# VectorE's order at the end of each Runge-Kutta stage: part, filler and q of one half of the features, then part and q of the other

## The chip, the cores and the metric

The program runs on all 8 cores of one Trainium2 chip. Every core takes 8 of the 64 sequences of the batch, and the cores exchange nothing. The metric is device time in microseconds (us) of the slowest core, taken as the median of several runs. TensorE multiplies matrices, VectorE (DVE in the profile), ScalarE (ACT) and GpSimd (POOL) do elementwise work, and SyncE starts the transfers. Every engine goes through its own list of instructions in the order in which it was written and waits on semaphores for the others.

## What is computed

Two recurrences run over 64 time steps. The first is a GRU cell, and its output is added to the input x; the sum drives the second, a FitzHugh-Nagumo oscillator that is stepped with a classical Runge-Kutta scheme of four stages. The output is that sum plus the trace of q.

```python
def cell(h, x):                       # 64 steps, h starts at cond
    gi, gh = x @ W_ih + b_ih, h @ W_hh + b_hh
    r, z = sigmoid(i_r + h_r), sigmoid(i_z + h_z)
    n = tanh(i_n + r * h_n)
    return (1 - z) * n + z * h

def _derivative(q, p, drive, coupling, bias):
    dq = q - q**3 / 3 - p + drive + tanh(q) @ coupling.T + bias
    dp = 0.08 * (q + 0.7 - 0.8 * p)
    return dq, dp
# per step: four derivatives, each at a state made from the one before;
# q and p are clipped to +-20 at the end of the step
```

Shapes: x is 64 x 64 x 512, cond 64 x 512, W_ih and W_hh 512 x 1536, the coupling 512 x 512.

## The kernel before

**Layout.** The 512 features lie on 128 partitions in 4 blocks, and a core's 8 sequences are the columns. A state is therefore a tile of 128 x 32 numbers, and half of its features, two blocks, are 128 x 16. "First half" below is features 0 to 255, "second half" 256 to 511. Products run in fp16 with both factors split into a high and a low part.

**One time step.** Step t has the four stages n = 4t to 4t + 3 of the oscillator and, between them, the GRU cell of step t + 1. In each stage

- ScalarE (`tanh`, line 409) takes tanh of q twice for each half: once rounded into the fp16 operand `mov`, once in fp32 into `t32`. The first half comes first.
- VectorE (`low_tanh`, line 674) writes the low part of that operand, `t32` less `mov`, for each half.
- TensorE (`stage`, line 268) makes 32 products: 16 with the low weights (8 of them with the first half of `mov`, then 8 with the second), then 16 with the high weights, which also want the low parts. Of these the first 8 complete the sums of the first half of the features in the bank `cur[.][0]`, the last 8 the second half in `cur[.][1]`, and `cur_sum` is raised after each.
- VectorE meanwhile makes `sq` (q squared), `v` (the cubic) and `base` over all 32 columns (`square`, `cubic`, `add_base`, lines 685 to 699). As soon as the sums are there it makes, for each half, `part` = low column of the sums + `base` (`add_low`, line 708) and the next `q` = high column + `part` (`next_q`, line 717). After the fourth stage q goes to `qraw`, and `clip_q` makes the first q of the next step from it.

The next stage's tanh of a half wants that half of q only, while `sq` wants both halves.

**What covers what.** TensorE has the GRU's sums to do while q and tanh are made: 32 products each for the reset gate behind stage 0, for the update gate behind stage 1, and for the candidate behind stage 3. Behind stage 2 stands nothing, except that in 12 of the 64 steps a row of late input products (`late_input_row`, 12 matmuls of 256 columns) stands there. GpSimd does the slow sums: `zs`, terms of `lin`, `rhn`, `npre`, `hmn`, the residual sum `x` when a new h is there, and the output `y` when q is clipped.

**Order.** It is written by hand: VectorE's list is the loop `for t in range(T)` at line 774 and following. Between the instructions of the chain stand single ones of the GRU and of the slow sums, here called fillers: `add_term` (`lin`), `reset_low` to `state_side_high` (`r0`, `hn0`, `r1`, `hn1`), `update_low` and `update_high` (`z0`, `z1`), `keep` and `new_h` (`zd`, `h`), `drive` (`E`), `next_z` (`z`) and `first_sum` (`w`). Nothing reorders them.

Of the kernel before, what the change touches and what calls it, by code (L numbers as in the profile page):

```python
# [49 lines left out]
def gru_fhn(nc, x, cond, w_ih, w_hh, vecs_in, coupling, out):  # L50
# [37 lines left out]
    def term(s, i):  # L88

        return TIMES[s] * (H[s][i] - (H[0][0] if i == 0 else 0))  # L90
# [12 lines left out]
    with ctx:  # L103
# [75 lines left out]
        def flat(t):  # L179
            return t[:, :, :].rearrange("p k b -> p (k b)")  # L180
# [414 lines left out]
        def _(dve):  # L595
            def stt(o, a, k, b, op0=ALU.mult, op1=ALU.add):
                return nc.vector.scalar_tensor_tensor(out=o, in0=a, scalar=k, in1=b, op0=op0, op1=op1)  # L597

            def axpy(o, a, k, b):

                return stt(flat(o), flat(a), k, flat(b))

            def columns(b, part, n=KC, first=0):

                return b[:, first * SLOT:(first + n) * SLOT].rearrange("p (k c) -> p k c", c=SLOT)[:, :, (HI, LO)[part]]
# [5 lines left out]
            def low_h(g):  # L611
                dve.wait_ge(hhi_done, g + 1)
                low(hmov[:, :, LO], h[:, :, :], H_SCALE, hmov[:, :, HI], hlo_done)

            def reset_low(g):

                dve.wait_ge(rn_sum, g + 1)
                stt(r0[:, :, :], columns(rn_b, 1), GRU_INV, gate_cols(ROW_R, KC, g)).then_inc(r0_done, 1)

            def reset_high(g):  # L620

                dve.wait_ge(r0_done, g + 1)
                stt(r1[:, :, :], columns(rn_b, 0), GRU_INV, r0[:, :, :]).then_inc(r1_done, 1)

            def state_side_low(g):

                stt(hn0[:, :, :], columns(rn_b, 1, KC, KC), GRU_INV, hn_bias[:, :, :]).then_inc(hn0_done, 1)

            def state_side_high(g):
                dve.wait_ge(hn0_done, g + 1)  # L630
                stt(hn1[:, :, :], columns(rn_b, 0, KC, KC), GRU_INV, hn0[:, :, :]).then_inc(hn1_done, 1)

            def update_low(g):
                dve.wait_ge(z_sum, g + 1)
                stt(z0[:, :, :], columns(z_b, 1), GRU_INV, gate_cols(ROW_Z, KC, g)).then_inc(z0_done, 1)

            def update_high(g):
                dve.wait_ge(z0_done, g + 1)
                stt(z1[:, :, :], columns(z_b, 0), GRU_INV, z0[:, :, :]).then_inc(z1_done, 1)

            def keep(g):
                dve.wait_ge(zg_done, g + 1)
                dve.wait_ge(hmn_done, g + 1)
                nc.vector.tensor_tensor(flat(zd), flat(zg), flat(hmn), ALU.mult).then_inc(zd_done, 1)
# [19 lines left out]
            def add_term(t, s, i):  # L664

                if i == 0:
                    first = (None, w1, w1x2, w1d3)[s]
                    dve.wait_ge((None, w1_done, w1x2_done, w1d3_done)[s], t + 1)
                    axpy(lin[s], z, term(s, 0), first).then_inc(lin_done[s], 1)
                else:  # L670
                    dve.wait_ge(lin_done[s], (s + 1) * t + i)
                    axpy(lin[s], q[i - 1], term(s, i), lin[s]).then_inc(lin_done[s], 1)

            def low_tanh(n, hf):
                k0, k1 = HALVES[hf]
                dve.wait_ge(t32_done, 2 * n + hf + 1)
                nc.vector.tensor_tensor(mov[n % 2][:, k0:k1, LO], t32[:, k0:k1, :], mov[n % 2][:, k0:k1, HI],  # L677
                                        ALU.subtract).then_inc(tl_done, 1)

            def clip_q(t):  # L680

                dve.wait_ge(q_done, 8 * t)
                nc.vector.tensor_scalar(flat(q[0]), flat(qraw), -CLAMP, CLAMP, ALU.max, ALU.min).then_inc(clip_done, 1)

            def square(n):
                s = n % 4
                if s == 0:
                    dve.wait_ge(clip_done, n // 4 + 1)
                else:
                    dve.wait_ge(q_done, 2 * n)  # L690
                nc.vector.tensor_tensor(flat(sq), flat(q[s]), flat(q[s]), ALU.mult).then_inc(sq_done, 1)  # L691

            def cubic(n):

                s = n % 4
                dve.wait_ge(sq_done, n + 1)
                stt(flat(v), flat(sq), LINEAR[s] / CUBE[s], flat(q[s]), ALU.subtract, ALU.mult).then_inc(v_done, 1)

            def add_base(t, s):
                n = 4 * t + s  # L700
                dve.wait_ge(v_done, n + 1)
                if s == 0:
                    dve.wait_ge(w1_done, t + 1)
                else:
                    dve.wait_ge(lin_done[s], (s + 1) * (t + 1))
                axpy(base, v, -CUBE[s], lin[s]).then_inc(base_done, 1)

            def add_low(n, hf):
                k0, k1 = HALVES[hf]
                if hf == 0 and n % 4 == 0:  # L710
                    dve.wait_ge(base_done, n + 1)
                dve.wait_ge(cur_sum, 2 * n + hf + 1)
                if hf == 0 and n % 4 > 0:
                    dve.wait_ge(base_done, n + 1)
                stt(part[:, k0:k1, :], columns(cur[n % 2][hf], 1, k1 - k0), C_OUT[n % 4], base[:, k0:k1, :]).then_inc(part_done, 1)

            def next_q(n, hf):
                k0, k1 = HALVES[hf]
                o = q[n % 4 + 1] if n % 4 < 3 else qraw
                dve.wait_ge(part_done, 2 * n + hf + 1)  # L720
                stt(o[:, k0:k1, :], columns(cur[n % 2][hf], 0, k1 - k0), C_OUT[n % 4], part[:, k0:k1, :]).then_inc(q_done, 1)

            def next_z(t):
                dve.wait_ge(zs_done, 4 * t)
                nc.vector.tensor_scalar(flat(z), flat(zs), Z_LOW, Z_HIGH, ALU.max, ALU.min).then_inc(z_done, 1)
# [51 lines left out]
            for t in range(T):  # L777
                more = t + 1 < T
                n = 4 * t

                if t > 0:
                    clip_q(t)
                low_tanh(n, 0)
                square(n)
                low_tanh(n, 1)
                cubic(n)
                add_base(t, 0)
                add_term(t, 1, 0)
                add_low(n, 0)
                add_low(n, 1)  # L790
                next_q(n, 0)
                next_q(n, 1)
                add_term(t, 1, 1)

                square(n + 1)
                low_tanh(n + 1, 0)
                cubic(n + 1)
                low_tanh(n + 1, 1)
                add_base(t, 1)
                if more:  # L800
                    if t + 1 == HALF_T:
                        dve.wait_ge(gi_done, ITEMS + MG)
                    reset_low(t + 1)
                    state_side_low(t + 1)
                    reset_high(t + 1)
                add_low(n + 1, 0)
                if more:
                    state_side_high(t + 1)
                add_low(n + 1, 1)
                next_q(n + 1, 0)  # L810
                next_q(n + 1, 1)
                add_term(t, 2, 2)

                square(n + 2)
                low_tanh(n + 2, 0)
                cubic(n + 2)
                low_tanh(n + 2, 1)
                if more:
                    update_low(t + 1)
                add_base(t, 2)  # L820
                if more:
                    update_high(t + 1)
                add_low(n + 2, 0)
                add_term(t, 3, 3)
                add_low(n + 2, 1)
                next_q(n + 2, 0)
                if more:
                    keep(t + 1)
                next_q(n + 2, 1)

                if more:
                    new_h(t + 1)
                square(n + 3)
                low_tanh(n + 3, 0)
                cubic(n + 3)
                low_tanh(n + 3, 1)
                if t + 2 < T:
                    low_h(t + 2)
                add_base(t, 3)
                if more:  # L840
                    drive(t + 1)
                add_low(n + 3, 0)
                if more:
                    next_z(t + 1)
                add_low(n + 3, 1)
                next_q(n + 3, 0)
                next_q(n + 3, 1)
                if more:
                    first_sum(t + 1)
# [35 lines left out]
```

## Time and profile before

| what | value |
|---|---|
| time, median of 3 runs | 475.14 us (473.65 to 475.43) |
| the profiled execution: its time | 473.93 us |
| its slowest core, first to last instruction | 472.1 us (the eight: 468.6 to 472.1) |
| VectorE busy | 429.8 us, 91% of the span, 3429 instructions |
| TensorE busy, matmuls | 412.0 us, 87%, 14624 matmuls |
| ScalarE, GpSimd busy | 296.7 us and 221.6 us |
| from one stage 3 to the next without late input products | 6.48 us (305.72 to 312.20) |

Busy time of an instruction counts from its start to its end, and two instructions of one engine may overlap. In the timeline a row is a start, a duration, the engine, line, operation, output and inputs; an "x2" is two instructions in a row, merged, whose duration spans both. Lines are those of helpers, so that 597 stands for many VectorE instructions and one tells them apart by the tile. "mov" of VectorE is the low part, "mov" of ScalarE the high part. The step read closely runs from 299.24 to 305.72 us and into the next; all steps from about 240 us on look the same to within 0.01 us.

### The profile page before, as it was taken

The numbers are of one execution on the slowest core, as the hardware profiler recorded it, in microseconds if no ns is written. First come the engines' busy times: TensorE is split into PE (matmuls) and PEld (weight loads), VectorE is DVE, ScalarE is ACT, GpSimd is POOL, SyncE is SP. The second block draws the span as 40 slices with busy tenths as digits, with TensorE's granted clock in tenths as the row PEclk, the third lists the DMA queues.
The fourth block names the chain that finished last, engine by engine and source line by source line (L and its number), as shares of the span: only waits on it lengthen the run. The fifth ranks groups of instructions, "written<-read, shape, count | busy, mean of one in ns | idle before, by whom it ended". The sixth has DMA issues, their size and how long they took to land.

```text
span 472.1 us, 37247 instructions; the slowest of 8 cores (468.6 to 472.1 us)
## 1 busy us (share of the span) xinstructions
PE 412.0 (87%) x14624; PEld 400.2 (85%) x14624; DVE 429.8 (91%) x3429; ACT 296.7 (63%) x2039; POOL 221.6 (47%) x914
## 2 busy tenths in 40 slices
PE   0776969999999999999889888899888898888894
PEld 0676868999999999999889888889888898888894
DVE  2677986999999999999999999999999999999996
ACT  3675554666666666666666666666666666666663
POOL 0002663554455444544555454555454555455553
PEclk9997798999999999999999999999999999999996
DMA  6970000000000000000000000000000000000000
GB/s 149 327 240 3 6 3 3 1 13 1 1 1 1 13 1 1 1 13 1 3 5 1 13 1 1 1 13 1 1 2 0 13 1 1 1 13 1 1 1 13
DMA packets 5835, 10.21 MB, mean 22 GB/s; under 512 B 896, under 2 KB 1920, under 8 KB 5760
## 3 DMA queue, kind: packets, MB, share of 16 engines
q1 hardware_dynamic: 5760, 9.47, 6.8%
q14 instruction: 60, 0.49, 0.4%
q8 instruction: 15, 0.25, 0.2%
HBM read 8.42 MB, written 1.05 MB: 20 GB/s over the span
## 4 chain that ended last, share of the span: by engine, by line
PE 73%; DVE 16%; ACT 4%; issue 3%; DMA 2%; SPq 1%; POOL 1%; POOLq 0%; DVEq 0%
PE cur L275 39%; PE rn_b L249 10%; PE rn_b L251 10%; PE x_b L227 5%; DVE part L597 4%; DVE q L597 3%; PE z_b L251 3%; PE z_b L249 3%; ACT mov L417 3%; PE cur L227 2%; DMA wih_raw<-in_w_ih 2%; DVE mov L677 2%; DVE lin L597 2%; DVE z L597 1%; DVE base L597 1%
## 5 line engine op out<-in xcount | busy, mean ns | idle before, releaser
L275 PE MATMUL cur<-mov,cpl_lo 128*128 128x32 f16 x4096 | 143.6, 177 | 36.1 <-ACT mov L417 33.2
L275 PEld LDWEIGHTS cur<-mov,cpl_lo 128*128 128x128 f16 x4096 | 122.7, 96 | 42.2 <-ACT mov L417 38.7
L275 PE MATMUL cur<-mov,cpl_hi 128*128 128x32 f16 x4096 | 147.1, 177 | 0.9 <-DVE mov L677 0.9
L275 PEld LDWEIGHTS cur<-mov,cpl_hi 128*128 128x128 f16 x4096 | 126.0, 96 | 1.6 <-DVE mov L677 1.3
L249 PE MATMUL rn_b<-hmov,whh_lo 128*128 128x32 f16 x2048 | 118.6, 176 | 0.0
L251 PE MATMUL rn_b<-hmov,whh_hi 128*128 128x32 f16 x2048 | 118.6, 176 | 0.0
L417 ACT ACTIVATE mov<-q 128x16 f16<-128x16 f32 x384 | 80.3, 209 | 50.9 <-DVE q L597 46.2
L249 PEld LDWEIGHTS rn_b<-hmov,whh_lo 128*128 128x128 f16 x2048 | 108.5, 96 | 0.0
L251 PEld LDWEIGHTS rn_b<-hmov,whh_hi 128*128 128x128 f16 x2048 | 108.4, 95 | 0.0
L597 DVE SCALAR_TENSOR_TENSOR part<-cur,base 128x16 f32<-128x16 f32 x512 | 86.4, 174 | 11.8 <-PE cur L275 11.2
L677 DVE TENSOR_TENSOR mov<-t,mov 128x16 f16<-128x16 f32 x512 | 90.8, 177 | 5.9
L501 POOL TENSOR_TENSOR zs<-zs,zterm 128x32 f32<-128x32 f32 x192 | 48.2, 251 | 65.3 <-ACT zterm L375 65.3
L418 ACT ACTIVATE t<-q 128x16 f32<-128x16 f32 x384 | 77.2, 201 | 0.0
L249 PE MATMUL z_b<-hmov,whh_lo 128*128 128x32 f16 x1024 | 59.5, 177 | 0.0
L251 PE MATMUL z_b<-hmov,whh_hi 128*128 128x32 f16 x1024 | 59.5, 177 | 0.0
L417 ACT ACTIVATE mov<-qraw 128x16 f16<-128x16 f32 x128 | 26.8, 209 | 51.4 <-DVE qraw L597 51.4
L597 DVE SCALAR_TENSOR_TENSOR q<-cur,part 128x16 f32<-128x16 f32 x384 | 58.9, 169 | 0.0
L249 PEld LDWEIGHTS z_b<-hmov,whh_lo 128*128 128x128 f16 x1024 | 54.4, 96 | 0.0
L251 PEld LDWEIGHTS z_b<-hmov,whh_hi 128*128 128x128 f16 x1024 | 54.3, 95 | 0.0
L501 POOL TENSOR_TENSOR lin<-lin,lin_term 128x32 f32<-128x32 f32 x192 | 47.9, 249 | 9.7 <-DVE hn L597 0.4
L597 DVE SCALAR_TENSOR_TENSOR v<-sq,q 128x32 f32<-128x32 f32 x256 | 51.4, 201 | 0.0
L691 DVE TENSOR_TENSOR sq<-q 128x32 f32<-128x32 f32 x256 | 51.3, 200 | 0.0
(78 smaller groups left out, 804.0 us busy)
## 6 DMA issues: line engine op xcount, KB each, us to landing
wih_raw<-in_w_ih SPq DMA_DIRECT2D x12, 256.0 KB, 8.5
whh_raw<-in_w_hh SPq DMA_DIRECT2D x12, 256.0 KB, 8.8
xr<-in_x SPq DMA_DIRECT2D x2, 512.0 KB, 9.8
cpl_raw<-in_coupling SPq DMA_DIRECT2D x4, 256.0 KB, 12.0
out<-y SPq DMA_DIRECT2D x8, 128.0 KB, 2.0
vecs<-in_vecs SPq DMA_DIRECT2D x1, 14.0 KB, 1.8
h<-in_cond SPq DMA_DIRECT2D x1, 16.0 KB, 7.3
```

Source lines behind the costliest of these rows:

```text
L227: last = nc.tensor.matmul(out_cols, wp, xp, start=start and k == e == 0, stop=False, skip_group_check=True)
L249: nc.tensor.matmul(slot[:, WITH_LOW_WEIGHTS], whh[1][:, k, m * P:(m + 1) * P], hmov[:, k, WITH_LOW_WEIGHTS], start=first and i == k == 0, ...
L251: last = nc.tensor.matmul(slot[:, WITH_HIGH_WEIGHTS], whh[0][:, k, m * P:(m + 1) * P], hmov[:, k, WITH_HIGH_WEIGHTS], start=False, stop=Fa ...
L275: return nc.tensor.matmul(slot[:, cols], wp[:, k, m * P:(m + 1) * P], t[:, k, cols], start=start, stop=False, skip_group_check=True)
L417: nc.scalar.activation(mov[n % 2][:, k0:k1, HI], src[:, k0:k1, :], ACT.Tanh).then_inc(th_done, 1)
L418: nc.scalar.activation(t32[:, k0:k1, :], src[:, k0:k1, :], ACT.Tanh).then_inc(t32_done, 1)
L501: return nc.gpsimd.tensor_tensor(flat(o), flat(a), flat(b), op)
L597: return nc.vector.scalar_tensor_tensor(out=o, in0=a, scalar=k, in1=b, op0=op0, op1=op1)
L677: nc.vector.tensor_tensor(mov[n % 2][:, k0:k1, LO], t32[:, k0:k1, :], mov[n % 2][:, k0:k1, HI], ALU.subtract).then_inc(tl_done, 1)
L691: nc.vector.tensor_tensor(flat(sq), flat(q[s]), flat(q[s]), ALU.mult).then_inc(sq_done, 1)
```

## The change

In each of the four stages VectorE's second `part` and first `q` change places, so that the first half's q no longer stands behind the second half's part. In stage 0 the filler `add_term(t, 1, 0)` also moves from ahead of the first `part` to behind it. No instruction is added or taken away, and no other engine's list changes.

```diff
                 add_base(t, 0)
+                add_low(n, 0)
                 add_term(t, 1, 0)
-                add_low(n, 0)
+                next_q(n, 0)
                 add_low(n, 1)
-                next_q(n, 0)
                 next_q(n, 1)
                 add_term(t, 1, 1)
...
                 add_low(n + 1, 0)
                 if more:
                     state_side_high(t + 1)
+                next_q(n + 1, 0)
                 add_low(n + 1, 1)
-                next_q(n + 1, 0)
                 next_q(n + 1, 1)
...
                 add_low(n + 2, 0)
                 add_term(t, 3, 3)
+                next_q(n + 2, 0)
                 add_low(n + 2, 1)
-                next_q(n + 2, 0)
                 if more:
                     keep(t + 1)
                 next_q(n + 2, 1)
...
                 add_low(n + 3, 0)
                 if more:
                     next_z(t + 1)
+                next_q(n + 3, 0)
                 add_low(n + 3, 1)
-                next_q(n + 3, 0)
                 next_q(n + 3, 1)
```

VectorE at the end of stage 0 and the beginning of stage 1, before (`cur00` and `cur01` are the sums of the first and the second half, `q2` the state for stage 1):

```order
L597 SCALAR_TENSOR_TENSOR base<-v,w1 128x32
L597 SCALAR_TENSOR_TENSOR lin2<-z,w1 128x32
L597 SCALAR_TENSOR_TENSOR part<-cur00,base 128x16
L597 SCALAR_TENSOR_TENSOR part<-cur01,base 128x16
L597 SCALAR_TENSOR_TENSOR q2<-cur00,part 128x16
L597 SCALAR_TENSOR_TENSOR q2<-cur01,part 128x16
L597 SCALAR_TENSOR_TENSOR lin2<-q1,lin2 128x32
L691 TENSOR_TENSOR sq<-q2 128x32
```

The same place in the changed kernel:

```order
L597 SCALAR_TENSOR_TENSOR base<-v,w1 128x32
L597 SCALAR_TENSOR_TENSOR part<-cur00,base 128x16
L597 SCALAR_TENSOR_TENSOR lin2<-z,w1 128x32
L597 SCALAR_TENSOR_TENSOR q2<-cur00,part 128x16
L597 SCALAR_TENSOR_TENSOR part<-cur01,base 128x16
L597 SCALAR_TENSOR_TENSOR q2<-cur01,part 128x16
L597 SCALAR_TENSOR_TENSOR lin2<-q1,lin2 128x32
L691 TENSOR_TENSOR sq<-q2 128x32
```

The second half's part now stands directly ahead of the q that is made from it.

VectorE from the end of stage 2 into stage 3, before (`q4` is the state for stage 3, `zd` and `h` end the GRU cell):

```order
L597 SCALAR_TENSOR_TENSOR part<-cur00,base 128x16
L597 SCALAR_TENSOR_TENSOR lin4<-q3,lin4 128x32
L597 SCALAR_TENSOR_TENSOR part<-cur01,base 128x16
L597 SCALAR_TENSOR_TENSOR q4<-cur00,part 128x16
L644 TENSOR_TENSOR zd<-zg,hmn 128x32
L597 SCALAR_TENSOR_TENSOR q4<-cur01,part 128x16
L650 TENSOR_TENSOR h<-zd,n_gate 128x32
L691 TENSOR_TENSOR sq<-q4 128x32
```

The same place in the changed kernel:

```order
L597 SCALAR_TENSOR_TENSOR part<-cur00,base 128x16
L597 SCALAR_TENSOR_TENSOR lin4<-q3,lin4 128x32
L597 SCALAR_TENSOR_TENSOR q4<-cur00,part 128x16
L597 SCALAR_TENSOR_TENSOR part<-cur01,base 128x16
L644 TENSOR_TENSOR zd<-zg,hmn 128x32
L597 SCALAR_TENSOR_TENSOR q4<-cur01,part 128x16
L650 TENSOR_TENSOR h<-zd,n_gate 128x32
L691 TENSOR_TENSOR sq<-q4 128x32
```

The first half's q has moved one place forward, the second half's part one place back; `zd` stands where it stood.

## Rows read from the trace of the kernel before

**Rows 1.** The page: busy us, share of the span and instructions of each engine

```profile
PE 412.0 (87%) x14624; PEld 400.2 (85%) x14624; DVE 429.8 (91%) x3429; ACT 296.7 (63%) x2039; POOL 221.6 (47%) x914
```

**Rows 2.** Waits: engine, line, waited for, us in total, times, longest us

```profile
PE cur L275 <- ACT mov L417: 33.2, 55, 0.6
```

**Rows 3.** Timeline of TensorE, one step: products of stage 1 and of stage 3

```profile
302.55 0.55 PE L275 MATMUL cur<-mov,cpl_lo 128*128 128x32 f16 x16
302.95 0.55 PE L275 MATMUL cur<-mov,cpl_hi 128*128 128x32 f16 x16
...
305.72 0.58 PE L275 MATMUL cur<-mov,cpl_lo 128*128 128x32 f16 x16 [0.60 <-ACT mov L417]
306.14 0.61 PE L275 MATMUL cur<-mov,cpl_hi 128*128 128x32 f16 x16
```

**Rows 4.** Timeline of VectorE, from stage 3 into stage 0

```profile
300.11 0.17 DVE L597 SCALAR_TENSOR_TENSOR part<-cur,base 128x16 f32<-128x16 f32 x1
...
300.40 0.29 DVE L597 SCALAR_TENSOR_TENSOR qraw<-cur,part 128x16 f32<-128x16 f32 x2
...
300.73 0.18 DVE L683 TENSOR_SCALAR q<-qraw 128x32 f32<-128x32 f32 x1
...
301.05 0.25 DVE L691 TENSOR_TENSOR sq<-q 128x32 f32<-128x32 f32 x1
```

**Rows 5.** Timeline of VectorE, from stage 0 through the end of stage 1

```profile
301.33 0.19 DVE L597 SCALAR_TENSOR_TENSOR v<-sq,q 128x32 f32<-128x32 f32 x1
301.56 0.20 DVE L597 SCALAR_TENSOR_TENSOR base<-v,w 128x32 f32<-128x32 f32 x1
...
301.81 0.31 DVE L597 SCALAR_TENSOR_TENSOR part<-cur,base 128x16 f32<-128x16 f32 x2
302.03 0.29 DVE L597 SCALAR_TENSOR_TENSOR q<-cur,part 128x16 f32<-128x16 f32 x2
...
302.36 0.19 DVE L691 TENSOR_TENSOR sq<-q 128x32 f32<-128x32 f32 x1
...
302.68 0.18 DVE L597 SCALAR_TENSOR_TENSOR v<-sq,q 128x32 f32<-128x32 f32 x1
...
303.34 0.17 DVE L597 SCALAR_TENSOR_TENSOR part<-cur,base 128x16 f32<-128x16 f32 x1
...
303.64 0.29 DVE L597 SCALAR_TENSOR_TENSOR q<-cur,part 128x16 f32<-128x16 f32 x2
```

**Rows 6.** Timeline of VectorE, from stage 2 into stage 3

```profile
304.97 0.17 DVE L597 SCALAR_TENSOR_TENSOR part<-cur,base 128x16 f32<-128x16 f32 x1
...
305.16 0.17 DVE L597 SCALAR_TENSOR_TENSOR part<-cur,base 128x16 f32<-128x16 f32 x1
305.24 0.17 DVE L597 SCALAR_TENSOR_TENSOR q<-cur,part 128x16 f32<-128x16 f32 x1
305.32 0.18 DVE L644 TENSOR_TENSOR zd<-zg,hmn 128x32 f32<-128x32 f32 x1
305.42 0.17 DVE L597 SCALAR_TENSOR_TENSOR q<-cur,part 128x16 f32<-128x16 f32 x1
...
305.65 0.18 DVE L691 TENSOR_TENSOR sq<-q 128x32 f32<-128x32 f32 x1
...
305.89 0.25 DVE L597 SCALAR_TENSOR_TENSOR v<-sq,q 128x32 f32<-128x32 f32 x1
306.06 0.16 DVE L677 TENSOR_TENSOR mov<-t,mov 128x16 f16<-128x16 f32 x1
```

**Rows 7.** Timeline of ScalarE, first tanh ahead of stage 1, both ahead of stage 3

```profile
302.23 0.22 ACT L417 ACTIVATE mov<-q 128x16 f16<-128x16 f32 x1 [0.38 <-DVE q L597]
...
305.45 0.22 ACT L417 ACTIVATE mov<-q 128x16 f16<-128x16 f32 x1 [0.21 <-DVE q L597]
...
305.68 0.20 ACT L417 ACTIVATE mov<-q 128x16 f16<-128x16 f32 x1
```

**Rows 8.** Timeline of GpSimd, the residual sum in stage 3

```profile
305.81 0.28 POOL L514 TENSOR_TENSOR x<-xr,h 128x32 f32<-128x32 f32 x1 [0.79 <-DVE h L650]
```

## The prediction

> **What bounds the kernel now.** I read the busy shares first, then the waits, then one step's timeline engine by engine. The shares point nowhere alone: VectorE is busy 91%, TensorE's matmuls 87% [rows 1]. The waits tell which engine's idle time recurs: TensorE waited 55 times for ScalarE's `mov`, 0.6 us each, 33.2 us in all [rows 2]. The timeline places it: once a step, ahead of stage 3 at 305.72, the one place without GRU sums to cover the round from sums over part, q and tanh back to TensorE [rows 3]. With 12 of 64 steps covered by late input products, 52 steps show it. The other three rounds are hidden, but barely: ahead of stage 1 the first tanh ends at 302.23 + 0.22 = 302.45 [rows 7] and TensorE starts at 302.55 [rows 3]. From the end of a tanh to the products takes 305.72 - 305.67 = 0.05 [rows 3, 7], so 0.05 is spare there.
>
> Inside stage 3 a second thing ends late. Its high products take 0.61 where stage 1's take 0.55 [rows 3]: their second quarter waits for VectorE's low part of the second half, 306.06 + 0.16 = 306.22 [rows 6], while the first four products would be through at 306.14 + 4 x 0.026 = 306.24 (16 products in 0.42, 305.72 to 306.14). So stage 3 begins by the first half's q, but its end is set by the chain from the second half's q over `sq`, `v` and that `mov`.
>
> **The change part by part.** Nothing is added, so only starts move. Three durations decide, all from rows. A VectorE instruction that waits for nothing starts 0.08 behind a 16-column one (305.16, 305.24, 305.32) and 0.10 behind a 32-column one (305.32, 305.42) [rows 6], although each runs 0.17 to 0.18. One that wants its forerunner's result starts 0.04 after that ends: `v` 301.33 + 0.19 = 301.52, `base` 301.56, 0.23 from start to start [rows 5]; for part and q that is 0.17 + 0.04 = 0.21. ScalarE takes up a q 0.04 after its end and starts the second half's tanh 0.23 after the first's (305.45, 305.68) [rows 7].
>
> Count each stage from the first part's start. The second q of a merged pair starts 0.29 - 0.17 = 0.12 after the first. Before, the two q start at +0.22 and +0.34 in stage 0 (302.03 less 301.81), +0.30 and +0.42 in stage 1 [rows 5], +0.27 and +0.45 in stage 2 [rows 6], +0.29 and +0.41 in stage 3 [rows 4]. After, in all four: filler +0.08, first q +0.21 (it waits for its part, one instruction in front), second part +0.29, second q +0.50; in stage 2 `zd` stands between them and hides part of the wait, but not all (0.29 + 0.08 + 0.10 = 0.47). So **the first q comes earlier by 0.01, 0.09, 0.06 and 0.08, the second later by 0.16, 0.08, 0.05 and 0.09.** The sums for the second part are there in time (it ran at +0.19 to +0.21 before). The added bubble is the wait of the second q for a part that stands directly in front; behind it on VectorE queue `lin`, `sq`, both low `mov`, `v` and `base`, and TensorE waits for those.
>
> *The gain.* Only stage 3 waits for the first tanh: 0.06 a step at the most, 52 x 0.06 = 3.1 us. But the two q now lie 0.29 apart where ScalarE needs 0.23, so the second tanh starts by its q, at 304.97 + 0.50 + 0.17 + 0.04 = 305.68, as before [rows 7]. TensorE begins earlier by 0.06 and then stands for it: its first eight products take 0.21, and the second eight start where they did. Gain about 0.
>
> *Stage 2 into 3.* `sq` wants both halves: 305.68 instead of 305.65. `zd` starts at 304.97 + 0.29 + 0.08 = 305.34 instead of 305.32, so h and GpSimd's residual sum `x`, which follows h, come 0.02 later. `v` ran 0.25 instead of 0.18 while `x` had just begun at 305.81 [rows 6, 8]; I take it that the stretch ends with `x`, so the low `mov` comes 0.02 later, and with it the stage's end. Cost 0.02, between -0.05 (the stretch gone) and +0.05 (all of the q's delay).
>
> *Stage 0 into 1.* `sq` moves by 0.16 to 302.52. Before, `v` at 302.68 did not wait for it (302.36 + 0.19 + 0.04 = 302.59): 0.09 is slack, 0.07 is left. `v`, `base`, the three reset instructions and the first part of stage 1 follow each other closely, and that part, at 303.34, started just as its sums came (302.95 + 7 x 0.026 + 0.18 = 303.31). So it moves by 0.07; the second low `mov`, behind `v`, holds TensorE's high products by about as much. Cost 0.07, between 0 and 0.16.
>
> *Stage 1 into 2.* The second q and with it `sq` come up to 0.08 later. Between `sq` and `v` stands a low `mov` that waits for ScalarE's fp32 tanh of the first half, which held `v` back by 0.09 in the same place of stage 1, and the first q comes 0.09 earlier here. Cost 0, at the most 0.08.
>
> *Stage 3 into 0.* The clip at 300.73 moves by 0.09, to 300.82. `sq` at 301.05 had waited behind a low `mov` [rows 4], and clip + 0.18 + 0.04 = 301.04, so nothing is lost. `sq` ran 0.25 there, against 0.18 in stage 3 [rows 4, 6], and the likely cause is GpSimd's `y`, which the clip sets off just ahead of it. With the clip later, `y` begins later against `sq` and may no longer stretch it: a gain of up to 0.25 - 0.18 = 0.07 for `base` of stage 0. I take 0.03.
>
> **Sum** for a step: 0.07 + 0 + 0.02 - 0.03 = 0.06; 52 x 0.06 = 3.1 us. In the 12 covered steps the late products hide the round behind stage 2, so that only the 0.07 at stage 1 counts, of which the 0.03 come off: 12 x 0.04 = 0.5 us. Together 3.6 us: the profiled execution's 473.93 (span 472.1) would be 477.5, and the median of 475.14 becomes **478.7**, 0.75% slower. The bounds: `y`'s gain lies in a round that is hidden and can only pay costs back, so the best is the 0.06 of the first q ahead of stage 3, -3.1 us; at worst 0.16 + 0.08 + 0.05 = 0.29 count in each of 52 steps, 15 us. I stay near the lower third, since the rows show 0.09 of slack ahead of `v` and a `mov` ahead of it that is not later.
>
> One rule speaks for another outcome. The rows show independent instructions 0.08 to 0.10 apart and dependent ones 0.21 to 0.23 [rows 5, 6]. The Trainium skill, page "VectorE: DVE Perf Modes", section "The DRAIN you can't avoid", has every operation wait until the pipe is empty and says of chained operations that a semaphore after each costs nothing extra; this trace does not agree on either point.
>
> **The rivals.**
> 1. *Not slower but faster: the wait for a part directly in front costs no more than its place.* Then the second q starts at 0.27 + 0.09 = +0.36, earlier than before in three stages, and the first q's 0.08 reaches TensorE through both halves: 52 x 0.08 = 4.2 us, 470.9. It is what the section named above would give here. Against it stand the 0.23 of `v` and `base`. Chance 0.03.
> 2. *Faster: the stretches by GpSimd go.* If `x` no longer stretches `v` in stage 3 (0.25 - 0.18 = 0.07 back, more than the 0.05 that the q costs) and `y` leaves `sq` alone (0.07, as much as stage 0 costs), up to the 0.06 ahead of stage 3 stays: 3.1 us, 472.0. It decides by 0.05 of `x` against `v`, and the rows have `x` moving with `v`. Chance 0.10.
> 3. *No change.* The 0.07 from `y` comes whole and meets the 0.07 of stage 0: 0.02 a step is left, 1.0 us, 476.2; it decides by whether `y` begins behind `sq`, and `y` follows the clip while `sq` now does too. Chance 0.30.
> 4. *VectorE becomes the bound all round.* With 91% busy its list may have no slack left once bubbles are added; then the second q's delays, 0.16 + 0.08 + 0.05 + 0.09 = 0.38 less the 0.09 of slack and the 0.03, count in all 64 steps: 0.26 x 64 = 17 us, 492. Against it: the clip's delay meets a wait that was there. Chance 0.12.
>
> That the change does something else than it says can't be: the order is the written one, and VectorE's list shows it.
>
> **How the numbers follow.** The forecast, 477.5 to 485.5, has 0.45. About 0.5% (2.4 us) is what a measurement of this kernel can tell from no change. Faster by more: rivals 1 and 2, 0.13. Within: 0.30. Slower: 0.45 + 0.12 = 0.57. The range leaves out rival 1, about half of 2 and most of 4: 473.0 to 485.5.
>
> **What would show it.** In the changed profile the two q should lie 0.29 apart in every stage and the second 0.21 behind its part. The wait ahead of stage 3 should shrink by about 0.06 and a new one appear in its low products, for ScalarE's second `mov`. The steps should be about 6.54 us apart where they were 6.48. Waits of TensorE for VectorE's `mov` in stage 1 would confirm the 0.07; none, and a step of 6.48, would show that the second half's delay is hidden. A second q less than 0.15 behind its part would overturn the whole sum.

## The result and the profile after

The changed kernel takes 478.16 us, the median of 20 runs (477.11 to 482.33), against 474.37 (473.54 to 478.47) for the kernel before in as many. The ratio is **1.0076, with a 95% interval of 1.0061 to 1.0092**: about 3.6 us slower. The prediction was 478.7 from 475.14, which is 0.75%.

The page of the changed kernel, busy us of each engine (against [rows 1]):

```profile
span 476.6 us, 37247 instructions; the slowest of 8 cores (473.7 to 476.6 us)
...
PE 419.2 (88%) x14624; PEld 405.5 (85%) x14624; DVE 430.0 (90%) x3429; ACT 317.3 (67%) x2039; POOL 221.4 (46%) x914
```

VectorE has the same work in the same time. TensorE and ScalarE are busy 7 and 21 us longer without one more instruction: a wait within a row of products, and tanh pairs that overlap less, as will be seen. The waits, as in [rows 2]:

```profile
PE cur L275 <- ACT mov L417: 30.2, 55, 0.6
```

3.0 us of TensorE's wait ahead of stage 3 are gone, the 0.06 a step that the first q was to bring, and yet the steps have become longer. The clip comes once a step. Its instructions between 240 and 457 us (count, duration least, median and most in ns, first and last start in us), in the kernel before:

```profile
L683 DVE TENSOR_SCALAR q<-qraw x34: 181/182/183, 242.4 to 456.4; 128x32 f32<-128x32 f32 x34
```

and in the changed kernel:

```profile
L683 DVE TENSOR_SCALAR q<-qraw x33: 181/182/183, 245.1 to 454.4; 128x32 f32<-128x32 f32 x33
```

So 214.0 / 33 = 6.485 us a step before and 209.3 / 32 = 6.541 after, 0.056 more. The same 64 steps at 0.056 are 3.6 us, the whole loss. The stage in which it arises shows in the median time from a stage's first part to the next stage's. The table has the slowest core of either kernel in the second half of the run; steps with late input products lie in the first half and are taken from there.

| from the first part of | before | after | change | predicted |
|---|---|---|---|---|
| stage 0 to stage 1 | 1.534 | 1.599 | +0.065 | +0.07 |
| stage 1 to stage 2 | 1.627 | 1.635 | +0.008 | 0 |
| stage 2 to stage 3 | 1.615 | 1.609 | -0.006 | +0.02 |
| stage 3 to stage 0 | 1.704 | 1.690 | -0.014 | -0.03 |
| a step without late input products | 6.480 | 6.533 | +0.053 | +0.06 |
| a step with them | 6.95 | 7.01 | +0.06 | +0.04 |

Over all eight cores of either kernel the medians of the four changes are +0.063, +0.003, -0.001 and -0.008, so only the first is clear; the slowest core of the kernel before takes 6.480 a step where the others take 6.47.

The timelines show how. VectorE of the changed kernel, stage 0 into 1, then stage 2 into 3, then stage 3 into 0 (start, duration, engine, line, operation):

```profile
298.39 0.17 DVE L597 SCALAR_TENSOR_TENSOR part<-cur,base 128x16 f32<-128x16 f32 x1
...
298.61 0.17 DVE L597 SCALAR_TENSOR_TENSOR q<-cur,part 128x16 f32<-128x16 f32 x1
298.70 0.16 DVE L597 SCALAR_TENSOR_TENSOR part<-cur,base 128x16 f32<-128x16 f32 x1
298.89 0.18 DVE L597 SCALAR_TENSOR_TENSOR q<-cur,part 128x16 f32<-128x16 f32 x1
...
299.11 0.19 DVE L691 TENSOR_TENSOR sq<-q 128x32 f32<-128x32 f32 x1
...
299.33 0.19 DVE L597 SCALAR_TENSOR_TENSOR v<-sq,q 128x32 f32<-128x32 f32 x1
299.46 0.18 DVE L677 TENSOR_TENSOR mov<-t,mov 128x16 f16<-128x16 f32 x1
...
299.89 0.19 DVE L597 SCALAR_TENSOR_TENSOR r<-rn_b,r 128x32 f32<-128x32 f32 x1
299.99 0.17 DVE L597 SCALAR_TENSOR_TENSOR part<-cur,base 128x16 f32<-128x16 f32 x1
...
302.56 0.23 DVE L597 SCALAR_TENSOR_TENSOR v<-sq,q 128x32 f32<-128x32 f32 x1
...
304.16 0.19 DVE L691 TENSOR_TENSOR sq<-q 128x32 f32<-128x32 f32 x1
...
304.63 0.25 DVE L597 SCALAR_TENSOR_TENSOR base<-v,w 128x32 f32<-128x32 f32 x1
```

The two q start at +0.21 and +0.50 from the first part, 0.29 apart, and the second 0.20 behind its own part (rows are rounded to 0.01). TensorE, stages 1 and 3 of the same step (against [rows 3]):

```profile
299.14 0.60 PE L275 MATMUL cur<-mov,cpl_lo 128*128 128x32 f16 x16
299.59 0.57 PE L275 MATMUL cur<-mov,cpl_hi 128*128 128x32 f16 x16
...
302.32 0.66 PE L275 MATMUL cur<-mov,cpl_lo 128*128 128x32 f16 x16 [0.55 <-ACT mov L417]
302.82 0.58 PE L275 MATMUL cur<-mov,cpl_hi 128*128 128x32 f16 x16
```

and ScalarE's tanh ahead of them (against [rows 7]):

```profile
298.81 0.22 ACT L417 ACTIVATE mov<-q 128x16 f16<-128x16 f32 x1 [0.36 <-DVE q L597]
299.10 0.22 ACT L417 ACTIVATE mov<-q 128x16 f16<-128x16 f32 x1
299.23 0.20 ACT L418 ACTIVATE t<-q 128x16 f32<-128x16 f32 x1
...
302.05 0.22 ACT L417 ACTIVATE mov<-q 128x16 f16<-128x16 f32 x1 [0.15 <-DVE q L597]
302.34 0.22 ACT L417 ACTIVATE mov<-q 128x16 f16<-128x16 f32 x1
```

In stage 1 the low products now take 0.45 until the high ones start (299.14 to 299.59), where before it was 0.40 [rows 3]. They do not wait ahead of the first product but in the middle, for the second half's tanh, which ends at 299.10 + 0.22 = 299.32; the second eight want it at 299.14 + 8 x 0.025 = 299.34, and with the 0.05 from a tanh to the products they start at 299.37 at the earliest. By the single products in the trace they start 0.037 late, and starting again costs another 0.014.

A last 0.014 stands in the high products, which take 0.57 where it was 0.55. It falls on the fifth, the first that wants VectorE's second low `mov`: the next product follows it after 0.039 instead of 0.025, as behind the ninth low one, which has waited too. That is so in 97% of the steps of the second half, on all cores, and in none of the kernel before. The fifth starts at 299.69, 0.057 behind the end of that `mov` at 299.64; the fifth of stage 3 in the kernel before, which waits plainly, starts 0.057 behind its `mov` too (306.28, 306.23). The low `mov` itself starts at 299.46, as soon as ScalarE's second fp32 tanh has ended at 299.43. So the three pieces, 0.065 together, all follow from the late second q by way of ScalarE. In stage 3 the same wait had been forecast: TensorE starts earlier and stands in its low products, 0.66 instead of 0.58.

### The profile page after: what moved, and what is told of

Read it like the earlier page. It is cut to its first block, busy times and chain, and to the rows that moved or that the text cites. A ratio compares the mean times of both kernels' runs of the same rounds, so it can differ in the third digit from the quotient of the medians.

```text
span 476.6 us, 37247 instructions; the slowest of 8 cores (473.7 to 476.6 us)
## 1 busy us (share of the span) xinstructions
PE 419.2 (88%) x14624; PEld 405.5 (85%) x14624; DVE 430.0 (90%) x3429; ACT 317.3 (67%) x2039; POOL 221.4 (46%) x914
## 4 chain that ended last, share of the span: by engine, by line
PE 67%; DVE 23%; ACT 4%; issue 3%; DMA 2%; POOL 1%; SPq 0%; POOLq 0%; DVEq 0%; ACTq 0%
PE cur L275 36%; PE rn_b L251 10%; PE rn_b L249 10%; PE x_b L227 5%; DVE part L597 5%; DVE q L597 4%; DVE mov L677 3%; ACT mov L417 3%; PE cur L227 3%; DVE lin L597 2%; DMA wih_raw<-in_w_ih 2%; DVE base L597 2%; DVE sq L691 2%; DVE z L597 2%; PE z_b L249 1%
## 5 line engine op out<-in xcount | busy, mean ns | idle before, releaser
L275 PE MATMUL cur<-mov,cpl_lo 128*128 128x32 f16 x4096 | 151.2, 177 | 33.1 <-ACT mov L417 30.2
L275 PEld LDWEIGHTS cur<-mov,cpl_lo 128*128 128x128 f16 x4096 | 128.7, 96 | 40.6 <-ACT mov L417 35.7
L417 ACT ACTIVATE mov<-q 128x16 f16<-128x16 f32 x384 | 83.5, 217 | 40.4 <-DVE q L597 36.0
L677 DVE TENSOR_TENSOR mov<-t,mov 128x16 f16<-128x16 f32 x512 | 92.2, 180 | 0.0
L597 DVE SCALAR_TENSOR_TENSOR q<-cur,part 128x16 f32<-128x16 f32 x384 | 67.0, 175 | 4.4
L417 ACT ACTIVATE mov<-qraw 128x16 f16<-128x16 f32 x128 | 27.8, 217 | 45.4 <-DVE qraw L597 45.4
L597 DVE SCALAR_TENSOR_TENSOR v<-sq,q 128x32 f32<-128x32 f32 x256 | 50.2, 196 | 0.0
```

Of the source, the lines that this page charges most:

```text
L275: return nc.tensor.matmul(slot[:, cols], wp[:, k, m * P:(m + 1) * P], t[:, k, cols], start=start, stop=False, skip_group_check=True)
L417: nc.scalar.activation(mov[n % 2][:, k0:k1, HI], src[:, k0:k1, :], ACT.Tanh).then_inc(th_done, 1)
```

## The experiments

Durations and offsets are read from regular steps. T below is the theory that TensorE's wait for the second tanh in stage 1 (in the low products, and in the high ones for the low `mov` made from it) costs the 0.065, V that VectorE's chain `sq`, `v`, `base`, reset instructions, part does.

**1. Stage 0 changed alone, and all but stage 0.** The first kernel has of the diff only the part in stage 0, the second only the parts in stages 1 to 3.

```diff
                 add_base(t, 0)
-                add_term(t, 1, 0)
                 add_low(n, 0)
-                add_low(n, 1)
+                add_term(t, 1, 0)
                 next_q(n, 0)
+                add_low(n, 1)
                 next_q(n, 1)
```

In the second kernel, here for stage 1 and likewise in stages 2 and 3:

```diff
-                add_low(n + 1, 1)
                 next_q(n + 1, 0)
+                add_low(n + 1, 1)
                 next_q(n + 1, 1)
```

> Only stage 0 is changed as in the change; stages 1 to 3 stand as before. Theory A (the forecast's sum: the cost is stage 0's second q, 0.16 us later, of which 0.065 reach the first part of stage 1; the other three stages cost about nothing): 0.065 us in each of 64 steps, +4 us, steps of 6.54 us apart. Rival B (every stage pays in proportion to the delay of its own second q, 0.16, 0.08, 0.05, 0.09 us): 0.16 of 0.38 of the 3.6 us, +1.5 us.

> Stages 1 to 3 are changed, stage 0 stands as before. Theory A: between -1 us and 0, since the changed kernel's stages 1, 2 and 3 measured +0.008, -0.006 and -0.013 us a step against before. Rival B: the rest of the 3.6 us, +2.1 us.

The first took 481.6 us against 477.55 of the kernel before on the same chip, 1.010 (1.007 to 1.013); the second 477.01, 1.000 (0.998 to 1.002). The clip, in the kernel with stage 0 alone:

```profile
L683 DVE TENSOR_SCALAR q<-qraw x34: 181/181/182, 241.0 to 456.7; 128x32 f32<-128x32 f32 x34
```

and in the one with stages 1 to 3:

```profile
L683 DVE TENSOR_SCALAR q<-qraw x33: 180/182/182, 245.8 to 452.8; 128x32 f32<-128x32 f32 x33
```

That is 215.7 / 33 = 6.536 and 207.0 / 32 = 6.469. Stage 0 carries the whole loss; the other three stages gain and lose together nothing that can be measured.

**2. The filler's place.** Stage 0 in the new order, but with `add_term(t, 1, 0)` left ahead of the first part.

```diff
                 add_term(t, 1, 0)
                 add_low(n, 0)
-                add_low(n, 1)
                 next_q(n, 0)
+                add_low(n, 1)
                 next_q(n, 1)
```

> Stage 0 alone, second part and first q exchanged, but the filler lin stays ahead of the first part. Theory A: the filler ahead of the part lies in the 0.06 us that the part waits for base anyway, and behind it in the wait of the first q, so both q start where they do in only0: the same as only0, +4 us. Rival C (the filler's move is what costs, since it now stands between part and q): near 0.

481.33 us, 1.0094 (1.0063 to 1.0124), with steps of 6.533 as in the changed kernel (on seven of the eight cores; 6.549 on the slowest). The filler's move costs nothing; the swap of part and q does.

**3. The second q held back, everything else as before.** Two instructions on tiles that nobody reads stand ahead of the second q of stage 0: memsets at first, then additions of two constant tiles.

```diff
+            def hold():
+                for i in range(2):
+                    nc.vector.tensor_tensor(idle[i][:, 0:4, :], drive_bias[:, 0:4, :], hn_bias[:, 0:4, :], ALU.add)
...
                 next_q(n, 0)
+                hold()
                 next_q(n, 1)
```

> The kernel before with two memsets of a scratch tile (128x32) ahead of stage 0's second q, so that this q starts about 0.16 us later and nothing else is moved. Theory A (lateness of the second q alone makes the loss): as only0, +4 us, within 1.5 us by how long the memsets hold. Rival D (the loss comes from what the new order does besides: the first q earlier, ScalarE idle between its two tanh, collisions with GpSimd): under +1.5 us.

> The kernel before with two additions of constant tiles into scratch (128x32) ahead of stage 0's second q, in place of the memsets, which had held it for 0.04 us only: now the second q should start 0.16 to 0.18 us later, and nothing else is moved. Theory A (lateness of the second q alone makes the loss): steps of 6.53 to 6.56 us, ratio 1.007 to 1.012. Rival D (the first q's place, or what else the new order does): steps under 6.49.

The memsets miss their aim: they ran in 0.085 us each, within the q's own wait, and held it by only 0.04. Regular steps were 6.47, and yet the kernel took 480.71 us, 1.007 (1.0045 to 1.0094): single steps were 0.15 to 0.3 longer. What those are stands in the last section; until then only regular steps count. The additions held the q by 0.23 and the kernel took 486.28, 1.0229 (1.0214 to 1.0245), with regular steps of 6.59 to 6.60. VectorE in one of them, from stage 0's first q:

```profile
370.00 0.17 DVE L598 SCALAR_TENSOR_TENSOR q<-cur,part 128x16 f32<-128x16 f32 x1
370.09 0.34 DVE L726 TENSOR_TENSOR idle<-drive_bias,hn_bias 128x32 f32<-128x32 f32 x2
370.35 0.16 DVE L598 SCALAR_TENSOR_TENSOR q<-cur,part 128x16 f32<-128x16 f32 x1
```

and TensorE's stage 1:

```profile
370.53 0.66 PE L276 MATMUL cur<-mov,cpl_lo 128*128 128x32 f16 x16
371.04 0.57 PE L276 MATMUL cur<-mov,cpl_hi 128*128 128x32 f16 x16
```

A late second q alone makes the loss: 0.23 less the 0.09 of slack is 0.14, and the step grew by 0.12. The low products now take 0.51.

**4. The same delay behind the second q.** Two half-size additions follow it, so the tanh is in time and only VectorE's chain is late.

```diff
                 next_q(n, 1)
+                hold()
                 add_term(t, 1, 1)
```

> The kernel before with two additions of constant tiles into scratch (128x16) behind stage 0's second q: both q, and so both tanh, stay in time, and only VectorE's chain lin, sq, low parts, v, base of stage 1 comes about 0.17 us later. Theory A1 (VectorE's chain alone makes the loss, 0.17 less the 0.09 of slack): steps of 6.54 to 6.56 us. Rival A2 (TensorE's wait for the second tanh makes it, and VectorE's chain is only as late): steps under 6.50.

484.02 us, 1.0177 (1.0162 to 1.0193). VectorE's timeline in a regular step, second low `mov` to stage 1's first part:

```profile
375.95 0.17 DVE L678 TENSOR_TENSOR mov<-t,mov 128x16 f16<-128x16 f32 x1
376.07 0.29 DVE L598 SCALAR_TENSOR_TENSOR base<-v,lin 128x32 f32<-128x32 f32 x1
...
376.49 0.19 DVE L598 SCALAR_TENSOR_TENSOR r<-rn_b,r 128x32 f32<-128x32 f32 x1
376.60 0.17 DVE L598 SCALAR_TENSOR_TENSOR part<-cur,base 128x16 f32<-128x16 f32 x1
```

TensorE's timeline, stage 1 of the same step:

```profile
375.65 0.55 PE L276 MATMUL cur<-mov,cpl_lo 128*128 128x32 f16 x16
376.06 0.59 PE L276 MATMUL cur<-mov,cpl_hi 128*128 128x32 f16 x16
```

TensorE is not held in its low products (no gap in them; the high ones start 0.40 behind the first). Its high products take 0.59 instead of 0.55: the second low `mov` is late by VectorE's list here, 0.09 behind the end of ScalarE's fp32 tanh at 375.87, and the fifth product starts 0.058 behind its end at 376.12. The sums are there at 376.48, and the part starts at 376.60, directly behind `r`. So VectorE's chain alone can also set the stage. Its size is not clean in this step: `base` met GpSimd's `zs`, which starts at the same 376.07, and took 0.29; steps with that stretch are 6.61. In steps without it, 8 to 19 on each core, stage 0 to 1 takes 1.59, 0.06 more than before; the next stage gives 0.02 back, and the step is 6.51, 0.04 longer than the 6.47 of the kernel before.

**5. T or V.** In the changed kernel both end at one moment: `r` at 299.89 + 0.11 = 300.00, the sums at 299.59 + 7 x 0.026 + 0.18 + 0.04 = 299.99, the part at 299.99. To part them, an instruction is taken from VectorE's chain, once with stage 0 as before and once with it changed. First `hn0` goes, then `r0` instead.

```diff
-                dve.wait_ge(hn0_done, g + 1)
-                stt(hn1[:, :, :], columns(rn_b, 0, KC, KC), GRU_INV, hn0[:, :, :]).then_inc(hn1_done, 1)
+                stt(hn1[:, :, :], columns(rn_b, 0, KC, KC), GRU_INV, hn_bias[:, :, :]).then_inc(hn1_done, 1)
...
-                    state_side_low(t + 1)
```

```diff
-                dve.wait_ge(r0_done, g + 1)
-                stt(r1[:, :, :], columns(rn_b, 0), GRU_INV, r0[:, :, :]).then_inc(r1_done, 1)
+                dve.wait_ge(rn_sum, g + 1)
+                stt(r1[:, :, :], columns(rn_b, 0), GRU_INV, gate_cols(ROW_R, KC, g)).then_inc(r1_done, 1)
...
-                    reset_low(t + 1)
```

The second kernel of each pair has stage 0's edit of experiment 1 as well.

> The kernel before without state_side_low (hn0, one VectorE instruction of 0.10 us in stage 1): the low column of the candidate's hidden sums is left out. It is the measure for lean0. Stage 1's first part is no longer held by VectorE's own list there, only by its sums. Both theories: steps of 6.44 to 6.48 us.

> Stage 0 changed as in only0, and hn0 left out as in lean, so that VectorE's chain of stage 1 has 0.10 us to spare, more than the 0.065 by which it came late. Theory T (TensorE's wait for the second tanh in stage 1's low products, 0.04 and 0.015 for starting again, costs about as much by itself): steps 0.05 to 0.06 longer than lean's. Theory V (VectorE's chain from sq to part makes the loss alone): steps within 0.02 of lean's.

> The kernel before without reset_low (r0): the low column of the reset gate's hidden sums is left out, so that r1 no longer waits for r0, which had hidden what lean should have freed. It is the measure for free0. Both theories: regular steps of 6.46 to 6.48 us, and VectorE reaches stage 1's first part about 0.1 us before its sums.

> Stage 0 changed as in only0, and r0 left out as in free, so that VectorE's list of stage 1 has about 0.1 us to spare ahead of the first part, more than the 0.065 by which it came late. Theory T (TensorE's wait for the second tanh of stage 1 costs 0.055 by itself): regular steps 0.05 to 0.06 longer than free's, 6.52 to 6.53. Theory V (VectorE's chain makes the loss alone): regular steps within 0.02 of free's.

The first pair (479.77 us, 1.0097, 1.0078 to 1.0116; and 484.67, 1.0184, 1.0167 to 1.0200) tells nothing on this: `r1` then waited for `r0`, which had stood one place further ahead, and nothing came free (from `r0` to `r1` 0.22 with `hn0` and without). The second pair (479.75, 1.0086, 1.0057 to 1.0116; and 484.0, 1.0176, 1.0146 to 1.0205) does. VectorE's timeline without `r0`, stage 0 as before, from stage 0's first part to stage 1's:

```profile
352.21 0.31 DVE L597 SCALAR_TENSOR_TENSOR part<-cur,base 128x16 f32<-128x16 f32 x2
...
353.50 0.18 DVE L597 SCALAR_TENSOR_TENSOR r<-rn_b,gi 128x32 f32<-128x32 f32 x1
353.74 0.17 DVE L597 SCALAR_TENSOR_TENSOR part<-cur,base 128x16 f32<-128x16 f32 x1
```

TensorE's stage 1 there:

```profile
352.95 0.55 PE L275 MATMUL cur<-mov,cpl_lo 128*128 128x32 f16 x16
353.35 0.55 PE L275 MATMUL cur<-mov,cpl_hi 128*128 128x32 f16 x16
```

VectorE's timeline without `r0` and with stage 0 changed:

```profile
362.12 0.18 DVE L597 SCALAR_TENSOR_TENSOR part<-cur,base 128x16 f32<-128x16 f32 x1
...
363.49 0.18 DVE L597 SCALAR_TENSOR_TENSOR r<-rn_b,gi 128x32 f32<-128x32 f32 x1
363.72 0.17 DVE L597 SCALAR_TENSOR_TENSOR part<-cur,base 128x16 f32<-128x16 f32 x1
```

TensorE's stage 1 there:

```profile
362.87 0.60 PE L275 MATMUL cur<-mov,cpl_lo 128*128 128x32 f16 x16
363.32 0.57 PE L275 MATMUL cur<-mov,cpl_hi 128*128 128x32 f16 x16
```

In both the part starts 0.23 to 0.24 behind `r`, where 0.11 would do: VectorE is some 0.12 early and waits for the sums. The stage still grew from 1.53 (352.21 to 353.74) to 1.60 (362.12 to 363.72), and regular steps from 6.47 to 6.53. **T alone costs the 0.065.** Against the pair's first kernel, and counted from the first product, the second eight of the low products start 0.037 later, the first high product 0.052, and the last that the part wants 0.067. The last 0.015 arises again at the fifth high product, 0.057 behind the second low `mov`, which starts 0.034 behind ScalarE's second fp32 tanh.

V as the only cause falls. By itself it costs less than T: 0.04 a step, as the fourth experiment shows for a chain that is 0.17 late where the changed kernel's is 0.16. In the changed kernel both arrive together; by these numbers a cure for T alone would bring back an estimated 0.025 of the 0.065; it was not tried.

**6. A version that keeps the gain?** In stage 3 GpSimd's `x` stretches `v`. Two kernels put `x` behind GpSimd's last `next_p`, with `drive` (`E`), which needs it, later on VectorE; the first has stage 3 in the new order as well, the second the order of before and `first_sum` (`w`) behind the clip. The first's edit in part, then the second's:

```diff
-                    residual(t + 1)
                 next_p(t, 3, 4)
+                if more:
+                    residual(t + 1)
...
-                if more:
-                    drive(t + 1)
...
                 next_q(n + 3, 0)
+                add_low(n + 3, 1)
+                if more:
+                    drive(t + 1)
                 next_q(n + 3, 1)
```


```diff
                     state_less_candidate(t + 1)
-
-                    residual(t + 1)
                 next_p(t, 3, 4)
+                if more:
+                    residual(t + 1)
...
                     clip_q(t)
+                    first_sum(t)
...
                 add_base(t, 3)
-                if more:
-                    drive(t + 1)
...
                 next_q(n + 3, 1)
                 if more:
-                    first_sum(t + 1)
+                    drive(t + 1)
```

> An attempt at a faster kernel on the base of before: GpSimd makes the residual sum x behind the last zs, so that it does not stretch v and the low parts of stage 3 (0.05 us late by the 0.07 of stretch), and VectorE's stage 3 has part, z, q of the first half, then part, E, q of the second, with E in a wait that costs nothing. If the stretch alone holds stage 3's high products: 0.04 us in 52 steps, -2 us. If zs stretches base instead, or h's chain gets late: no change or slower by up to 2 us.

> The attempt of late_x mended: before's order of part and q in all stages; GpSimd makes x behind the last zs; E moves behind stage 3's second q, where the clip waits for that q anyway, and w behind the clip. In late_x stage 2 into 3 came down from 1.615 to 1.579 us and stage 3 into 0 rose, since E stood ahead of w and the clip. If that is the whole reason: steps of 6.44 to 6.45 us, -1.5 to -2.5 us. If x or w come too late for what follows: 6.48 or more.

Stage 2 to 3 fell from 1.615 to 1.57 in both, as expected, with `v` at 0.18 again. But the times were 478.08, 1.0056 (1.0042 to 1.0070), and 478.78, 1.0069 (1.0055 to 1.0083): in the first, `E` and `w` held the clip 0.15 longer; in the second, `w` behind the clip pushed the low `mov` and `sq` of stage 0 by 0.05, and from the middle of the run every second step is 0.09 longer still by a late start that the last section describes. So 0.04 was won in one stage and more than that lost in the next. No version faster than the kernel before was found.

## Why the prediction was right, and where not

- **Which offsets change.** Forecast +0.21, +0.29 and +0.50 for first q, second part and second q; measured +0.21, +0.30 and +0.50 in all four stages. The second q stands 0.20 behind its part, not the less than 0.15 that would have overturned the sum. With that rival 1 falls: here the q did wait for the end of the part before it (298.70 + 0.16 = 298.86, q at 298.89). The rule in the Trainium skill, page "VectorE: DVE Perf Modes", section "The DRAIN you can't avoid", by which semaphores between chained operations cost nothing extra, is not borne out here: 0.09 between independent instructions (298.61, 298.70), 0.19 between dependent ones (298.70, 298.89). The prediction took that section of the Trainium skill to make every operation wait for an empty pipe; it adds that a next operation that is not held starts earlier, and the 0.09, behind an instruction of 0.17, agrees with that.
- **The gain ahead of stage 3 is about 0.** Right, by the mechanism named: the wait fell from 0.60 to 0.55, and the low products took 0.66 instead of 0.58 for the second tanh.
- **Stage 0 into 1, 0.07.** The size was right (0.065), the step behind it only in part. The prediction had "the second low `mov`, behind `v`, holds TensorE's high products by about as much". It holds them by 0.014, at the fifth product, and not because it stands behind `v`: it starts 0.03 behind ScalarE's second fp32 tanh. The sign named for it, waits of TensorE for VectorE's `mov` in stage 1, is there, but at a fifth of the size. The other 0.051 is the second fp16 tanh in the low products (0.037, and 0.014 for starting again), a wait that the prediction had worked out for stage 3 only. By rows of before that tanh would have been there within 0.01 of its need, and two small things decided: with the q 0.29 apart ScalarE runs empty between them, and its second tanh takes 0.217 where one directly behind another takes 0.201; and TensorE loses the 0.014. VectorE's chain, with the forecast 0.16 - 0.09 = 0.07, does arrive at the same time to within 0.01, but by itself it is worth 0.04 a step. So the size was met in part by luck: the main carrier was one that the prediction did not have in this stage.
- **Stage 2 into 3, +0.02.** Not there: -0.006, and -0.001 over all cores. `zd`, `h` and `x` came 0.025 later as forecast, but `x` itself took 0.25 instead of 0.28 [rows 8], so it ended where it had, and the stretch of `v`, which the prediction let end with `x` and which does (0.05 behind it in both kernels), shrank to 0.23. GpSimd of the changed kernel:

```profile
302.50 0.25 POOL L514 TENSOR_TENSOR x<-xr,h 128x32 f32<-128x32 f32 x1 [0.81 <-DVE h L650]
...
304.21 0.26 POOL L539 TENSOR_TENSOR y<-x,q 128x32 f32<-128x32 f32 x1 [0.97 <-DVE q L683]
...
304.59 0.25 POOL L501 TENSOR_TENSOR zs<-zterm,q 128x32 f32<-128x32 f32 x1
```

- **Stage 3 into 0, -0.03.** Half of it or less, -0.014 (-0.008 over all cores). `y` starts at 304.21, 0.05 behind `sq`, and leaves it alone (0.19, before 0.25 [rows 4]); but the low `mov` behind it then takes 0.18 instead of 0.16, and `base`, which starts 0.05 behind `zs`, takes 0.25 instead of 0.20 [rows 5]. The stretch had moved on, not gone, which also decides rivals 2 and 3; and `x` still stretches `v`, as rival 2 needed it not to.
- **Covered steps, +0.04.** Mis-sized, +0.06, since the 0.03 did not come off.
- **Rival 4.** VectorE did not become the bound all round: only stage 0's delay counts, as the kernel with stages 1 to 3 alone shows.

The errors of the terms, +0.008, -0.026, +0.016 and -0.005, nearly cancel (over all cores +0.003, -0.021, +0.022 and -0.007): the sum of 0.06 met a measured 0.053 by some luck.

## What to carry to other kernels

An instruction placed directly ahead of the one that reads it cost its whole length here, 0.19 instead of 0.09, and something independent between the two was worth more than an earlier start of the first. When one half of a result comes earlier and the other later, look for who needs both: in one stage the early half was worth nothing, and in another the late half set the end. And this list, 90% busy, had two chains that ended within 0.01 of each other, so that taking time from one, as in the kernel without `r0`, gave nothing back.

## What the runs showed beyond that

**Every 128th VectorE instruction can start late.** The kernels of experiments 3, 4 and 5 had single steps 0.15 to 0.4 us longer than the rest, and the kernels without `hn0` or `r0` were 0.9% slower with less work and the same regular step. VectorE in the kernel without `r0`, at one such place:

```profile
322.47 0.19 DVE L644 TENSOR_TENSOR zd<-zg,hmn 128x32 f32<-128x32 f32 x1
322.86 0.18 DVE L597 SCALAR_TENSOR_TENSOR q<-cur,part 128x16 f32<-128x16 f32 x1 [0.20 <-issue]
```

The wait is for nothing that the profile shows. VectorE's records in the trace, those on semaphores included, are 64 a step in the kernel before, 66 with two added instructions, 63 with one removed. Between 245 and 455 us, on eight cores together, the kernel without `r0` has 84 instructions that start over 0.15 later behind the record ahead of them than is usual at their place, and 80 of them stand at the same position in every block of 128 records; with the memsets it is all 62. A transfer of instructions follows such a start by some 0.5 to 0.9 us. Transfers by the page of the same kernel (queue, kind: packets, MB, share):

```profile
q14 instruction: 60, 0.49, 0.4%
```

That is 8 KB each. With 64 records a step the end of a block falls on the same place in every second step, in the second half of the kernel before on stage 0's second low `mov`, where nothing is lost, and in the changed kernel too (0.012 at that `mov`, steps of 6.533 and 6.534 in turn): the result above is not touched by it. In the second kernel of experiment 6, whose edits moved that place, the `mov` starts 0.09 later in every second step, and the steps are 6.583 and 6.492 in turn; in the first it is 0.07, and 6.500 and 6.483. With 63 or 66 records the place wanders through the step and now and then hits the chain. The Trainium skill, page "Runtime: NRT & Kernel Launch", section "Instruction fetch mechanics", has instructions fetched in blocks of 16 KiB (256 of them) and crossing one mostly hidden; here the transfers are of 8 KB, the late starts come every 128 records, and they reach 0.37 us. This is read from the positions in the traces; a kernel padded back to 64 records was not tried.

**The clock fell behind some of them.** In the same kernel, the stretches ahead of and behind the late start at 322.86 (us, length, busy us and instructions of PE, PEld, DVE, ACT and POOL, granted clock, DMA share, GB/s):

```profile
319.00:322.70 3.70, 3.14 (x126) 3.04 (x122) 3.49 (x30) 2.44 (x17) 2.16 (x9) 1.00 0.12 40
322.70:326.50 3.80, 3.52 (x129) 3.43 (x130) 3.53 (x29) 2.27 (x19) 1.71 (x7) 0.78 0.01 2
```

TensorE waited once more than usual there (0.60 us ahead of stage 3, as in every step, and 0.23 within it at 323.34), and in a part of the second stretch its clock stood at the lower of the two levels (1.2 GHz). Five times between 280 and 345 us the clock fell so in that kernel, each time behind a late start; on the slowest cores of the kernels before and after it did not between 240 and 460 us. So an experiment that adds or removes instructions on a full engine carries this cost besides its own, and only regular steps, or kernels with as many instructions, can be compared.

**GpSimd stretches what starts just behind it.** A VectorE instruction on two SBUF tiles of 128x32 that starts 0.02 to 0.08 behind the start of a GpSimd sum took 0.22 to 0.27 instead of 0.18 (`v`, `sq`, `base`, `E`), and one that starts 0.08 to 0.11 behind it mostly 0.19 to 0.20. The size follows from one figure: from 245 to 455 us, over all cores, some 1550 such instructions of the kernel before and 775 of the changed one end about 0.045 to 0.05 behind the end of the sum, whenever they start. Where the two start within 0.02 of each other it is now the one and now the other that takes longer (`base` 0.29 in experiment 4). The added additions do the same, and when one instruction was moved away, the next one took the stretch.
